# A hybrid transformer kernel: triangular weights on ScalarE, feed-forward weights and first tokens transposed early, and a 16-bit exponent mask

**Profile.** The page is one execution under the profiler, slowest core; times in us unless marked ns, Lnnn a source line. Parts: engine busy times, 40 slices in busy tenths (PEclk is TensorE's granted clock), DMA queues, the critical chain, the costliest instruction groups (busy, mean ns, idle before and its releaser), DMA issues. The chain is left out here.

```text
span 1161.4 us, 18909 instructions
## 1 busy us (share of the span) xinstructions
PE 1003.8 (86%) x6123; PEld 588.9 (51%) x6123; DVE 902.2 (78%) x2246; ACT 647.3 (56%) x1083; POOL 525.6 (45%) x818
## 2 busy tenths in 40 slices
PE   6989999996899995577999999999999766688878
PEld 4467887845678874454222222232222234566656
DVE  5676986536899763999999999999999579587561
ACT  3654555333455543144488888878888722354343
POOL 1255654204665431464566737874532335403331
PEclk9989999998999998797599999999999978699979
DMA  6743232504332202000000001111110000000001
GB/s 186 243 148 120 82 100 67 187 1 146 111 108 73 73 0 69 0 1 1 1 1 1 1 19 38 55 37 56 44 49 1 4 22 1 0 1 2 1 1 37
DMA packets 50408, 60.56 MB, mean 52 GB/s; under 512 B 2154, under 2 KB 46098, under 8 KB 49812
## 3 DMA queue, kind: packets, MB, share of 16 engines
q1 hardware_dynamic: 50324, 59.51, 15.9%
HBM read 40.56 MB, written 18.94 MB: 51 GB/s over the span
## 5 line engine op out<-in xcount | busy, mean ns | idle before, releaser
L2118 DVE TENSOR_REDUCE BIG<-PS 128x1 f32<-128x512 f32 x512 | 319.1, 683 | 22.8 <-PE PS L1075 21.2
L1569 ACT ACTIVATE MID<-PS 128x1024 f32<-128x1024 f32 x193 | 192.0, 1025 | 36.1 <-PE PS L1085 34.4
L1075 PE MATMUL PS<-MID 64*128 64x512 bf16 x512 | 164.5, 402 | 7.9 <-DVE BIG L2118 3.7
L1085 PE MATMUL PS<-MID 64*128 64x512 bf16 x512 | 125.6, 386 | 2.8 <-ACT MID L1569 2.1
L1075 PEld LDWEIGHTS PS<-MID 64*128 64x128 bf16 x512 | 38.2, 94 | 171.8 <-DVE BIG L2118 148.4
L1099 PE MATMUL PS<-MID,BIG 128*32 128x512 f32 x772 | 113.9, 606 | 0.2
L825 PEld LDWEIGHTS PS<-BIG,MID 128*128 128x128 f32 x832 | 97.3, 192 | 6.4 <-issue 3.8
L796 PE MATMUL PS<-BIG,XNT 128*128 (+4 forms) x256 | 100.0, 513 | 0.0
L2351 POOL TENSOR_TENSOR MID<-MID 128x256 f32<-128x256 f32 x64 | 48.9, 765 | 110.3 <-ACT MID L1416 106.0
L1430 ACT COPY MID<-PS 128x512 f32<-128x512 f32 (+3 forms) x128 | 58.4, 508 | 72.4 <-PE PS L815 72.3
L825 PE MATMUL PS<-BIG,MID 128*128 (+1 forms) x832 | 98.1, 275 | 0.0
(11 more groups left out here) (326 smaller groups left out, 2242.6 us busy)
## 6 DMA issues: line engine op xcount, KB each, us to landing
skew<-MID SPq DMA_DIRECT2D x16, 1024.0 KB, 4.7
MID<-skew SPq DMA_DIRECT2D x16, 1024.0 KB, 5.6
BIG<-sums SPq DMA_DIRECT2D x2, 2048.0 KB, 11.7
MT<-in_L_ffn_up_weights SPq DMA_DIRECT2D x5, 512.0 KB, 3.8
NW<-in_L_ffn_down_weights SPq DMA_DIRECT2D x5, 512.0 KB, 3.6
BIG<-sums SPq DMA_DIRECT2D x4, 512.0 KB, 4.5
BIG<-sums SPq DMA_DIRECT2D x2, 1024.0 KB, 7.2
NW<-in_L_ffn_up_weights SPq DMA_DIRECT2D x4, 512.0 KB, 3.7
```

The lines of the kernel that those rows point to most:

```text
L1075: mm(d_bank(D_AT[e]), Q1T[u % 2][rows, h // 2, P * i:P * i + P], KT[u % 2][rows, h // 2, BANK * c:BANK * c + BANK], start=True, stop=True) ...
L1085: last = mm(slot[:, BANK * k:BANK * k + BANK], KT[u % 2][rows, r, P * j:P * j + P], Q2T[rows, r, BANK * c:BANK * c + BANK], start=True, st ...
L1569: nc.scalar.activation(PSLOT[n % NP], slot, ACT.Exp).then_inc(a_left, 1)
L2118: nc.vector.reduce_max(MX[:, u % 2, i, h, c:c + 1], d_bank(n), AX.X).then_inc(d_left, 1)
```

**Old kernel.**

- median of 3 runs: 1161.85 us (1160.81 to 1164.8)
- the profiled execution: span 1161.4 us
- TensorE busy: 1003.8 us, 86%
- VectorE busy: 902.2 us, 78%
- ScalarE busy: 647.3 us, 56%
- GpSimd busy: 525.6 us, 45%
- 100 to 440 us (first attention): TensorE 322.33, VectorE 254.05, ScalarE 167.21 of 340; granted clock 0.98
- 440 to 460 us (start of the first feed-forward part): TensorE 10.62, VectorE 4.79 of 20; granted clock 0.83
- 460 to 590 us (the part): TensorE 99.28, VectorE 123.08 of 130; granted clock 0.78
- 900 to 935 us (end of the rotary attention, start of the second part): TensorE 26.31, VectorE 15.68 of 35
- 935 to 1000 us (the second part): TensorE 42.37, VectorE 61.27 of 65

**Computes.**

```python
# block 1: attention with decay and one weight for each dyadic distance level
scores = jnp.einsum('bthd,bshd->bhts', q, k) * scale          # 8 heads of 128
decay = jnp.exp(jnp.where(mask, Gh[:, :, :, None] - Gh[:, :, None, :], -jnp.inf))
lamw = jnp.einsum('bthl,tsl->bhts', lam, lvl_oh)              # level = floor(log2(t - s)) + 1
A = scores * decay * lamw
y = jnp.einsum('bhts,bshd->bthd', A, v).reshape(b, t, H * HD)
out = y @ Wo.T + x                                            # then a layer norm

# blocks 2 and 4: feed-forward, every operand quantised in blocks of 16
def fp4_quant_dequant(x):
    xb = x.reshape(shape[:-1] + (shape[-1] // BLOCK, BLOCK))
    scale = jnp.maximum(jnp.max(jnp.abs(xb), axis=-1, keepdims=True) / 6.0, 1e-12)
    q = _GRID[jnp.searchsorted(_MID, jnp.abs(xb / scale))] * jnp.sign(xb / scale) * scale
    return q.reshape(shape)
gate, y = fp4_linear(x, w_gate), fp4_linear(x, w_up)          # 128 -> 352
h = _silu(gate) * y
return fp4_linear(h, w_down)                                  # 352 -> 128

# block 3: rotary attention, 16 heads of 8
out = jax.nn.softmax(att, axis=-1) @ kv;  return out @ Wout + bout
```

**Patch.** Seven things are done. (1) The triangular weights WT are made by ScalarE, with an activation of scale and bias, right behind the decay of the same head. (2) The transposes of the feed-forward weights, and of the first four tiles of quantised tokens, with their copies out of PSUM, move from the start of the first feed-forward part into the preparation of the second batch, at its items 4, 7, 10 and 13. (3) The first products of that part wait for the last values and no longer for the last tile's norm; ScalarE's norm of the last group comes behind the first Silu. (4) In the second feed-forward part the first tokens are transposed before the rotary attention's last transposes; the output products of the second batch come behind the first gate and up products, and their residual and statistics behind the first hidden quantisation. The table of Silu is loaded behind the last Exp. (5) In the second part the x jobs 2 and 3 follow h1 and h3 and no longer h0 and h2. (6) The exponent mask reads the upper 16 bits of each float and is held in bfloat16; clamp and multiplication of the mask run in bfloat16. (7) GpSimd's first early quantisation comes one tile sooner.

```diff
+        FFN_AT = {NPREP + 4: "gate", NPREP + 7: "up", NPREP + 10: "down", NPREP + 13: "tokens"}
...
-                if p % 2 == 0 and p // 2 + 2 < NG:
+                if p % 2 == f and p // 2 + 2 < NG:
                     jobs.append(("x", p // 2 + 2))
...
+        def q_half(m):
+            return m.bitcast(BF16)[:, 0:m.shape[1]]
# TensorE
+            def ffn_weights(what):
+                if what == "gate":
+                    pe.wait_ge(q_done, 2)
+                    pe.wait_ge(x_ready[1], NI - 1)
+                elif what == "tokens":
+                    pe.wait_ge(ffw_ready, 3)
+                    pe.wait_ge(q_done, q_index(0, "x", 0) + 1)
+                else:
+                    pe.wait_ge(ffw_ready, 1 if what == "up" else 2)
+                if what == "tokens":
+                    for t in range(GROUP):
+                        last = nc.tensor.transpose(bank(6)[:, P * t:P * t + P], XN[:, t, :], ident)
+                    last.then_inc(xt_psum[1], 1)
+                    return
...
             def prep(b):
                 for r, (kind, k) in enumerate(prep_items(b)):
                     n = b * NPREP + r
+                    if n in FFN_AT:
+                        ffn_weights(FFN_AT[n])
...
+            def first_tokens():
+                pe.wait_ge(q_done, q_index(1, "x", 0) + 1)
+                for t in range(GROUP):
+                    last = nc.tensor.transpose(bank(4)[:, P * t:P * t + P], XE[:, t, :], ident)
+                last.then_inc(xt_psum[3], 1)
...
                     if n >= 1:
                         pe.wait_ge(h_ready, n)
+                    else:
+                        pe.wait_ge(weighted, 2 + NT * H)
...
                 def down(p):
+                    if p < 2:
+                        pe.wait_ge(x_ready[k_ln], NT)
...
-                x_transposes(0)
-                if f == 0:
-                    weight_transposes()
                 for p in range(NT // 2 + 2):
                     if p < NT // 2:
                         gate_up(p)
+                    if f == 1 and p == 0:
+                        output_products()
...
+                first_tokens()
                 pe.wait_ge(d_left, len(D_AT))
                 for n, g in enumerate(range(NG // NB, NG)):
                     for t in range(GROUP):
-                        last = nc.tensor.transpose(bank(n)[:, P * t:P * t + P], AO[:, GROUP * g + t, :], ident)
+                        last = nc.tensor.transpose(bank((5, 7)[n])[:, P * t:P * t + P], AO[:, GROUP * g + t, :], ident)
                     last.then_inc(ao_psum, 1)
-                for n in range(NG // NB):
-                    pe.wait_ge(ao_ready, n + 1)
...
# ScalarE
                 nc.scalar.activation(E[:, k, P * i:P * i + P], CL[:, k, :], ACT.Exp,
                                      scale=-1.0).then_inc(decay_ready, 1)
+                for c in range((i >= 2) + (i >= 4)):
+                    nc.scalar.activation(WT[:, k, P * c:P * c + P], tril, ACT.Identity,
+                                         bias=SP[:, T, bass.ds(h * LV + (8 + c), 1)],
+                                         scale=DLT[:, T, c, bass.ds(h, 1)]).then_inc(wt_ready, 1)
...
+                if i >= 2:
+                    nc.scalar.activation(small_wt(h), tril, ACT.Identity, bias=SP[:, T, h * LV + 8:h * LV + 9],
+                                         scale=DLT[:, T, 0, h:h + 1]).then_inc(wt_ready, 1)
...
-                load_table(ACT.Silu)
-                layer_norm_finish(k_ln, NG - 1 if f == 0 else NG // NB)
-                evac_xt(k_ln, 0, 4)
                 if f == 0:
-                    act.wait_ge(ffw_psum, 1)
...
+                    load_table(ACT.Silu)
...
                         nc.scalar.activation(SG[p % 2], gates, ACT.Silu).then_inc(sg_ready, 1)
+                    if p == 0:
+                        layer_norm_finish(k_ln, NG - 1 if f == 0 else NG // NB)
...
+                        if e == LAST_S2:
+                            load_table(ACT.Silu)
...
+                evac_xt(3, 0, 4)
# VectorE
-                link(ts(m.bitcast(U32), v.bitcast(U32), 0x7F800000, None, ALU.bitwise_and))
+                high = v.bitcast(U16).rearrange("p (n o) -> p n o", o=2)[:, :, 1]
+                m = q_half(m)
+                link(ts(m.bitcast(U16), high, 0x7F80, None, ALU.bitwise_and))
                 link(ts(m, m, 1.0, 0.75 * 2.0 ** 23, ALU.max, ALU.mult))
                 tt(v, v, m, ALU.add).then_inc(q_round, 1)
...
                     dve.wait_ge(decay_ready, 2 * it + (T * H + k - 1))
-                    dve.wait_ge(ew_ready, ew_ready_at(T, it, k, -2))
...
-                for c in range((i >= 2) + (i >= 4)):
-                    ts(WT[:, k, P * c:P * c + P], tril, DLT[:, T, c, bass.ds(h, 1)],
-                       SP[:, T, bass.ds(h * LV + (8 + c), 1)], ALU.mult, ALU.add).then_inc(wt_ready, 1)
...
                     quantise(f, kind, k)
+                    if f == 1 and kind == "h" and k == 0:
+                        for n, g in enumerate(range(NG // NB, NG)):
+                            dve.wait_ge(bo_psum, n + 1)
+                            xg = X[:, GROUP * g:GROUP * g + GROUP, :].rearrange("p t d -> p (t d)")
+                            tt(xg, xg, bank(6 + n), ALU.add).then_inc(x_ready[3], GROUP)
+                            layer_norm_start(3, g)
# GpSimd
-                ptt(v, v, m, ALU.subtract).then_inc(q_diff, 1)
+                ptt(v, v, q_half(m), ALU.subtract).then_inc(q_diff, 1)
...
-                if stop > 1 and T - 1 in EARLY_X:
-                    quantise(0, "x", EARLY_X.index(T - 1))
+                if T == EARLY_X[0]:
+                    quantise(0, "x", 0)
+                if T - 1 == EARLY_X[1]:
+                    quantise(0, "x", 1)
```

More of the change, by code:

```diff
@@ L16 @@
 U32 = mybir.dt.uint32
+U16 = mybir.dt.uint16
 I32 = mybir.dt.int32
@@ L466, in build @@
         LAST_S1 = [e for e in PLAN if e[0] == "s1"][-1]
+        LAST_S2 = [e for e in PLAN if e[0] == "s2"][-1]
         def d_bank(n):
@@ L761, in gate_rows @@
                 nc.tensor.transpose(bank(6, P), GT[:], ident).then_inc(gr_psum, 1)
+            def ffn_weights(what):
[12 more added lines that the diff above has]
+                    return
+                for c in range(3):
+                    n = FCH[c]
+                    if what == "down":
+                        last = nc.tensor.transpose(PS[0:n, 6 * BANK + P * c:6 * BANK + P * c + P],
+                                                   FWD[:, P * c:P * c + n], ident)
+                    else:
+                        last = nc.tensor.transpose(bank(6)[:, P * c:P * c + n],
+                                                   FWR[0:n, 3 * (what == "up") + c, :], ident[0:n, 0:n])
+                last.then_inc(ffw_psum, 1)
             def prep(b):
@@ L880, in attend_small @@
                         pe.wait_ge(x_ready[1], T - 1)
+                    if T == NI:
+                        pe.wait_ge(xt_ready[1], 1)
                     mm(bank(6 + T % 2, D), XNT[:, P * T:P * T + P], ident, start=True, stop=False, skip_group_check=True)
@@ L918, in project, with output_products @@
                 mm(bank(qk_bank(T), 2 * D), XNT[:, P * T:P * T + P], BWQ, start=True, stop=True).then_inc(qk_psum, 1)
+            def first_tokens():
[3 more added lines that the diff above has]
+                last.then_inc(xt_psum[3], 1)
+            def output_products():
+                for n in range(NG // NB):
+                    pe.wait_ge(ao_ready, n + 1)
+                    for t in range(GROUP):
+                        last = mm(bank(6 + n)[:, P * t:P * t + P], AOT[:, n, P * t:P * t + P], BWO,
+                                  start=True, stop=True)
+                    last.then_inc(bo_psum, 1)
             def ffn(f):
@@ L923, in ffn @@
                 k_ln = 1 + 2 * f
[L924 to L936, removed]
                 def butterfly_columns():
@@ L1450, in small_evac, with ffn_weights @@
                 nc.scalar.copy(quarter(AT, h)[:, 0:w], bank(4 + bk, w)).then_inc(tr_ev[bk], 1)
+            def ffn_weights(what):
+                if what == "tokens":
+                    evac_xt(1, 0, 6)
+                    return
+                act.wait_ge(ffw_psum, 1 + ("gate", "up", "down").index(what))
+                if what == "gate":
+                    nc.scalar.copy(WGUT[:, 0:FF], bank(6, FF)).then_inc(ffw_ready, 1)
+                elif what == "up":
+                    nc.scalar.copy(WGUT[:, FF:2 * FF], bank(6, FF)).then_inc(ffw_ready, 1)
+                else:
+                    nc.scalar.copy(WDT[:, 0:2, :].rearrange("p c n -> p (c n)"), bank(6, 2 * P))
+                    nc.scalar.copy(WDT[0:FCH[2], 2, :], bank(6, 3 * P, FCH[2])[:, 2 * P:]).then_inc(ffw_ready, 1)
             for b in range(NB):
@@ L1578, in rotary_attention @@
                         nc.scalar.copy(OS[:, c, :], bank(PV_BANK)).then_inc(os_ready, 1)
+                evac_xt(3, 0, 4)
                 for n in range(NG // NB):
```

(10 more changed lines are left out.)

**After the run.** New time over old: 0.9829, so faster.

| | before | after |
|---|---|---|
| median | 1161.33 us (4 runs) | 1140.34 us (1138.18 to 1146.05, 4 runs) |
| ratio to before | | 0.9829, 95% interval 0.9803 to 0.9854 |
| the profiled execution | span 1161.4 us | span 1139.6 us |

What follows compares the result with a forecast made beforehand. The prediction took TensorE to limit the first attention's heavy tiles and VectorE the first feed-forward part. Its terms, -4 + 2 - 8.5 - 3.5 = -14 us with the mask at zero, gave 1148 us, range 1137 to 1158.

Steps and rivals of the forecast that it cites:

- The term of 8.5 us: First feed-forward part: products follow the attention's last sums directly, saving 8.5 us, which lasts because VectorE limits that part.
- A start at 444.9: First feed-forward part: with weights and tokens ready, the products start by 444.9 us.
- 5.1 us from TensorE's start to the hidden product: First feed-forward part: in the kernel before, VectorE's first hidden product came 5.1 us behind TensorE's start.
- This term of the sum: Exponent mask and clamp: quicker 16-bit clamp, perhaps slower strided mask; the pair put at zero, within 3 us in all.
- The second part's reordering: Second feed-forward part: 7.4 us gained at the start, 3.9 us given back, 3.5 us net saved.
- 7.4 us at the start: Second feed-forward part: VectorE's hidden product comes near 928.5 us instead of 935.91, a gain of 7.4 us.
- 3.9 us given back by moved residual work: Second feed-forward part: residual and norm statistics move behind the first quantisation on the limiting engine, giving back 3.9 us.
- the triangles off VectorE: First attention: triangular weights leave VectorE, 52.5 us over the heavy tiles, mostly off the path; 4 us expected back.
- the new work in the preparation: Second batch's preparation: the feed-forward weights' transposes and copies placed there cost about 2 us.
- The reason forecast for the heavy tiles: First attention, heavy tiles: TensorE is the limit, so most of the 52.5 us taken off VectorE is off the path.
- the gain among the light tiles: First attention: only among light tiles did TensorE wait for VectorE's weighting, 14.7 us in one batch; part of the 4 us.
- The danger I named: Attention tiles: ScalarE becomes the limit, costing TensorE 0.2 us a head, 25 us, about 1173 us; chance of slower 0.07.

**Why the prediction was right in its time and wrong in several of its terms.**

I forecast 1148 us, range 1137 to 1158, and the kernel takes 1140.34, against 1161.33 before (ratio 0.9829, interval 0.9803 to 0.9854). The main cause was named and sized 2 us too small, the mask's gain of 6 us or more was missed, and the second feed-forward part gave less than forecast. Errors of both signs left the forecast 7.7 us above the measured time; that it stayed inside the range is in part luck. The costs of undoing the parts one at a time, 10 to 12, 6 to 7.5, 0 to 2 and 3 us, make 19 to 25 together, each uncertain by some 4 us, against 20 to 21 saved.

**The main cause: the first feed-forward part starts 10.5 us earlier.** Predicted: products directly behind the attention's last sums, 8.5 us saved, kept because VectorE limits the part. VectorE's first hidden product (Silu of the gate times the up product, where each job of the hidden layer begins) came at 447.35 us instead of 457.87. With the early transposes undone the kernel is 0.9 to 1.05% slower, 10 to 12 us, and the first hidden product and the part's end both move by 11.5 us. So about half of the saving is here. The larger cause behind it is not the work moved but ScalarE's program order: its copies of weights and tokens stood behind a norm that waited 7.36 us for its numbers, as the trace of the kernel before shows.

```profile
449.53 1.65 ACT L1372 ACTIVATE XN<-X,nmr,rs_y 128x128 f32<-128x128 f32 x4 [7.36 <-POOL nmr L2315]
451.08 0.56 ACT L1367 COPY XNT<-PS 128x512 f32<-128x512 f32 x1
451.55 0.74 ACT L1494 COPY WGUT<-PS 128x704 f32<-128x704 f32 x1
```

With the transposes left late and only that norm put behind the first Silu, the first hidden product came at 450.02 us instead of 458.81, against 447.35 with everything moved. Early transposes with the norm left ahead of the Silu were not run; such a Silu could start at 451.2 us, where the norm ended, and the hidden product near 452 (an estimate from the trace of the kernel after, whose norm started at 449.51 and took 1.65), so that this step alone would also have given more than half. The term of 8.5 us was too small for two reasons. A start at 444.9 is only 7.9 us ahead of 452.77, so 8.5 does not follow from it, and 444.9 was the end of the late transposes, which the change takes away: the products started at 443.33. And 5.1 us from TensorE's start to the hidden product, taken from the kernel before, was too long; it took 4.0, and VectorE had other work until then. In the kernel before the eight products ran 4.20 us at a mean granted clock of 0.62 (its two levels are 0.5 and 1.0, 1.2 and 2.4 GHz), behind an idle stretch of 7.89 us; behind busy TensorE they took 2.53 us at 1.00. The idle stretch cost its own length and, behind it, 1.7 us for products at the lower clock.

**The mask: put at zero within 3 us, worth 6 to 7.5 us.** This term of the sum failed. With the mask put back to 32 bits alone the kernel took 0.5 to 0.65% longer, and its two feed-forward parts 6.6 to 7.9 us longer in the trace. I feared that picking every second 16-bit half would cost what the 16-bit clamp saves. It cost nothing: 0.53 us for 704 elements from packed 32-bit words and from strided 16-bit halves alike. The clamp fell from 0.53 to 0.34 us, on the engine that limits both parts. By the Trainium skill, "VectorE: DVE Perf Modes", section "What auto-detection actually checks", an operation whose single source and destination lie in SBUF runs two elements a cycle if their outermost extents are even or equal, a condition that names no element step, and four if besides every tensor is 16-bit and packed. The trace agrees: from 512 to 704 elements the mask grows from 0.43 to 0.53 us and the clamp from 0.29 to 0.34, half as much. The second half of the gain I hadn't thought of. GpSimd's subtraction that reads the mask fell from 1.67 to 1.52 us, and VectorE's next small instruction, which takes 0.20 us alone (at 915.45 us of the kernel after, with GpSimd idle), lasts until that subtraction ends where the two meet. They do not meet in every job, so its mean over the 16 hidden jobs differs between executions of one kernel too: 695 ns with the 32-bit mask, 604 and 530 in the two profiles of the kernel after. So VectorE gained 0.19 us and, by these means, 0.09 to 0.16 us more for each of 16 hidden jobs, 4.5 to 5.7 us, and about 0.29 us for each of 4 token jobs, 1.2 us: 5.7 to 6.9 us in all. The Trainium skill, "SBUF — State Buffer", section "Who interferes with whom", has it that a VectorE instruction with two SBUF inputs and a GpSimd instruction that reads SBUF exclude each other; by that rule the small instruction, which has two inputs in SBUF, must wait for the end of a subtraction that started before it. In the job traced, it does, to 0.05 us: with the 16-bit mask the subtraction started at 452.82 us and ended at 454.34, the small instruction started at 453.37 and ended at 454.39.

**The second part's reordering: 3.5 us forecast, at most 2 found.** Forecast was 7.4 us at the start and 3.9 us given back by moved residual work. The start gained more, 9.6 us counted from the rotary attention's last normalised output, and more was given back: besides the 3.9 us of residual work, VectorE waited 5.75 us before its second hidden product. ScalarE's program has the norm of both remaining groups in front of the second Silu, and their statistics now come late, behind the moved residual; it waited 10.65 us for them, and VectorE those 5.75 us for that Silu. The wait was missing from the forecast. With this part undone the stretch up to the last residual was 0.9 to 1.5 us longer, and the time 0 to 0.15%, which is not separable from nothing. It is the same pattern as the main cause, an in-order engine with a waiting norm ahead of work that is ready, made anew by the change.

```profile
924.15 1.65 ACT L1407 ACTIVATE XN<-X,nmr,rs_y 128x128 f32<-128x128 f32 x4 [10.65 <-POOL nmr L2365]
926.18 1.65 ACT L1407 ACTIVATE XN<-X,nmr,rs_y 128x128 f32<-128x128 f32 x4 [0.39 <-POOL nmr L2365]
927.74 0.73 ACT L1556 ACTIVATE MID<-PS 128x704 f32<-128x704 f32 x1
```

This is ScalarE's timeline in the kernel after; the idle time in brackets is charged to GpSimd's scale of the norm. That a Silu ahead of the norms would win the 5.75 us was not tried.

**The attention: the triangles off VectorE were to give 4 us, the new work in the preparation to cost 2.** Of these 2 us net none shows at the attention's end: its last residual starts at 445.82 us in both traces. The reason forecast for the heavy tiles holds: over 340 to 365 us TensorE was busy 25.00 of 25 us before and after, while VectorE fell from 24.78 to 18.44 us. There an engine that looked full beside a fuller one lost a quarter of its work with no gain in time. The step that failed is the gain among the light tiles: TensorE's wait for VectorE went from 14.7 to 13.7 us only. VectorE itself waited for GpSimd there, and GpSimd for the transfer of the level weights (17.8 us in 262 to 340 us after, 14.8 before). With the triangles back on VectorE the attention ended 1.2 to 1.8 us later, and the time was 2.7 us longer with intervals that overlap. But with the early transposes undone and the triangles left on ScalarE it ended at 445.91 us, no earlier than the kernel before with neither. So the triangles are worth nothing at that landmark by themselves and 1.2 to 1.8 us beside the new work, and 0 to 3 us in the time. The preparation of the second batch ended 1.3 us later with the new work, and the tiles behind it took that up; that the lighter VectorE is what let them do so fits these four ends and is not shown by more. The danger I named, ScalarE holding back its copies for TensorE, did not come: TensorE waited 0.2 us for them among the light tiles and was busy all the time among the heavy ones.

**Not forecast, and not settled: 4.9 us behind the second part.** Its code is the same, but from the last residual to the end the profiled executions took 154.25 us before and 149.3 after. They differ in the granted clock: 0.50 and 1.00 over the first 11 us. The kernel after, profiled again, had 0.52 there and took 150.5 us, so the clock of the first 11 us changes from one execution to another of the same kernel, and goes with only 1.2 us of the 4.9. The other 3.7 come later: in the stretches of 15 us that begin 90, 105 and 120 us behind the last residual, the granted clock was 0.77, 0.81 and 0.96 in the kernel before and 0.89, 0.89 and 1.00 in the second profile of the kernel after. Of five variants profiled, each with one part undone or reordered, only the one with the early transposes undone took 154.3 us like the kernel before; the others took 149.3 to 151.3. Whether an earlier arrival makes these slower stretches rarer or these are single draws stays open. The trace alone would credit the change with 21.8 us, where the medians say 21.0 and the ratio 19.9.

**What to carry to other kernels.**

At the head of a stage, look on every in-order engine for an instruction that waits on late data ahead of ones whose data are there; with the late transposes left in place, moving that one instruction was worth 8.8 of the 11.5 us here, and a reordering that makes the same pattern elsewhere gives most of its gain back. On the engine that limits a stage, count also what a shorter instruction of a neighbour does to its small instructions. Work taken off an engine that is nearly full can be worth little or nothing where another is full: compare start times of the same instruction late in the stage, not busy times.

**What the runs showed of the hardware that I had not expected.**

- A VectorE mask over 704 strided 16-bit halves (every second one) takes 0.53 us, as over 704 packed 32-bit words; packed 16-bit to packed 16-bit takes 0.34 us.
- A 32-element VectorE instruction with both inputs in SBUF lasted 1.02 or 1.18 us while GpSimd subtracted in SBUF, where the like instruction behind it took 0.18 us with no subtraction under way, and ended within 0.05 us of it.
- The same eight 128x352 products took 2.53 us at a granted clock of 1.00 right behind other products, 4.20 at 0.62 behind 7.89 us of idleness, and 5.06 at 0.50 behind 7.88 us.
- The same kernel showed a clock of 1.00 in one profiled execution and 0.52 in another, over the same 11 us of its work.
